# One chain of statistics arithmetic per prepared head group, and query turns at later steps

## The chip, the cores and the metric

The kernel runs on one core of a Trainium2 chip. The metric is the device time of one execution in microseconds; three runs of the kernel before gave 3852.51, 3852.6 and 3854.77 us, median 3852.6. The engines are called by their names in the profile: PE (TensorE), DVE (VectorE), ACT (ScalarE), POOL (GpSimd) and SP (SyncE, which issues the DMAs).

## The reference

The input x is 8 rows of 256 tokens x 256; each row has a context of 1601 x 256. One gated block is computed: attention, added to x with a gate, and then a mixture of experts with a shared expert, added with a second gate. The attention has 8 groups of two query heads of width 128, with one key and one value head per group:

```python
ln_out = _ln(hidden_states, ln_w, ln_b)
q  = _ln(_fp8_linear(ln_out, wq, ...).reshape(b, s, g, hpg, d), qln_w, qln_b)
k  = _ln(_fp8_linear(ln_out, wk, ...).reshape(b, s, g, d), kln_w, kln_b)
v  = _fp8_linear(ln_out, wv, ...)
core = _gqa(q, k, v)                      # tokens look at tokens
qx = _ln(_fp8_linear(ln_out, wqx, ...), qxln_w, qxln_b)
kx, vx = split(cond @ w_kv_x.T)
kx = _ln(kx.reshape(b, sc, g, d), kxln_w, kxln_b)
xout = _gqa(qx, kx, vx)                   # tokens look at the context
cat = concatenate([core, xout])
return (clip(cat / proj_smooth) to fp8) @ wproj.T * scales
```

`_ln` takes mean and variance over the 128 columns of a head and multiplies by the inverse square root of variance plus 1e-5. So for each group and each of 2 x 128 tokens there are five such statistics (two query heads, two cross query heads, one key), and for each of 13 tiles of context tokens one more.

## The kernel before

**Bodies.** The attention runs 64 times over (row, group). One body of 15 steps attends with the group at hand and, between the attention's matmuls, prepares the next group: projections, statistics, normalization, transposes, and the bound of the scores. Each engine has its own instruction stream, written by a class (`PE`, `ACTE`, `DVE`, `Pool`, `SP`) whose `body` goes through the same steps; semaphores join them. In step k, PE issues the scores of tile k + 2, then the step's jobs, then `pv(k)` (probabilities times values); ACT issues the two exps of tile k + 1, then the jobs; DVE makes the low halves `p_lo` of the even tiles and does the jobs; POOL makes the `p_lo` of the odd tiles. An engine works strictly in the order of its stream, so an instruction that waits holds all behind it.

**Jobs.** `STEP_JOBS` says which jobs fall in which step. A job is a group of PE matmuls into one of two slots of PSUM (`work`), taken alternately; the slot is free when the last reader of the job has gone, so a job waits for the readers of the job two before it. The jobs: `SP0`, `SP1` project the row's 2 x 128 tokens (queries, cross queries, key, value); ACT copies the result to `raw_self`, DVE makes `v_lo` and five `bn_stats`. `KV0` to `KV6` project two tiles of context each (`KV6` one, of 65 rows): ACT copies to `raw_k` and `v_hi`, DVE makes `v_lo` and two `bn_stats`. `OT` turns the finished output of the group before (ACT copies it to `catT`). `ST0`, `ST1` turn the normalized queries and keys, ACT and DVE split them into `selfT_hi` and `selfT_lo`. `KT0` (8 tiles) and `KT1` (5) turn the context keys, split into `kxT_hi` and `kxT_lo`. `MS0`, `MS1`, `MX0` to `MX7` multiply queries by keys for the largest score, which DVE reduces (`mx`, then `mx_neg`); `NS` and `NC` turn `mx_neg`, ACT copies it into `selfT_lo`. The next body's scores wait for `NC`.

**Statistics.** `bn_stats` leaves six numbers per column in `stats` (10 columns of tokens, 13 of context). `moments` (L157) makes mean and inverse root from them for many columns at once, with 17 small DVE instructions, the last ten a Newton iteration (`rsqrt`, L145), nearly each waiting for the one before. `norms` (L902) runs it twice in a body. Half 0 has 18 columns: the tokens' ten and context tiles 0 to 7. It is a generator, started in `KV3`, moved on by eight steps in `KV3` and eight in `KV4` (`NORM_JOBS`); `bend` puts one `bent` instruction (the head less its mean times a gain, 128 x 128) behind each of eight steps, and two small instructions then make `norm_bias` (L937, L939). Half 1 has the 5 columns of context tiles 8 to 12 and runs in one go in `KV6`.

**Who uses them.** ACT's `KV6` job ends with ten activations (L692) that scale `raw_self` and add `norm_bias`, five per tile of 128 tokens; `ST0` on PE waits for the first five (`self_norm`). POOL, in step 4, waits for half 0, makes six small key instructions (`key_terms`) and multiplies context tiles 0 to 7 by their inverse roots (L1104); in step 6 it does tiles 8 to 12 after waiting for half 1. `KT0` and `KT1` wait for these.

**Bodies with more work.** In group 0 of rows 1 to 7 the row before is projected in `PJ0` and `PJ1` (steps 5 and 6, 32 matmuls each). In group 1 of rows 0 to 6 DVE normalizes the next row's tokens, one piece (`next(tokens)`) at the end of each step from 5 on. In group 6 of these rows DVE rounds them (steps 3 and 9), POOL sums and subtracts for it (`round_tokens`, steps 4, 8, 10, 11), ACT and DVE split the next context (steps 6, 7, 10, 11), and `XA0`, `XA1` turn the tokens (steps 12, 13).

Of the kernel before, what the change touches and what calls it, by code (L numbers as in the profile page):

```python
# [19 lines left out]
ACT = mybir.ActivationFunctionType  # L20
# [11 lines left out]
G, HPG, D = 8, 2, 128  # L32
CK = H // P
ST = S // P
CT = (SC + P - 1) // P
# [9 lines left out]
SLICES = (0, D, EW, EW + D, QW)  # L45
# [10 lines left out]

STEP_JOBS = {0: ["SP0", "KV0"], 1: ["SP1", "KV1"], 2: ["KV2", "KV3"], 3: ["KV4", "KV5"], 4: ["KV6", "OT"], 5: ["ST0"],
             6: ["ST1", "KT0"], 7: ["MS0"], 8: ["MS1", "KT1"], 9: ["MX0", "MX1"], 10: ["NS", "MX2", "MX3"],
             11: ["MX4"], 12: ["MX5", "MX6"], 13: ["MX7"], 14: ["NC"]}
ROUND_JOBS = {12: ["XA0"], 13: ["XA1"]}  # L60
# [3 lines left out]
KV_TILES = [(2 * j, 2) for j in range(CT // 2)] + [(CT - 1, 1)]  # L64
KT_TILES = [(0, 8), (8, 5)]
# [88 lines left out]
MOMENT_STEPS = 4 + RSQRT_STEPS  # L154
# [18 lines left out]
def attention_block(nc, a, x1_dram, inv_smooth, slots):  # L173

    with ExitStack() as ctx:
# [262 lines left out]
        stat_step = sem("stat_step")  # L438
# [29 lines left out]
        EXP_CREDIT = 2  # L468
        CTX_HI_STEPS, CTX_LO_STEPS = (6, 10), (7, 11)
        DVE_LO = 8  # L470
        POOL_LO = NT - DVE_LO
# [185 lines left out]
        class ACTE(Body):  # L657
# [3 lines left out]
            def job(self, name, jobs):  # L661
# [17 lines left out]
                elif kind == "KV":  # L679
# [4 lines left out]
                    nc.scalar.activation(v_hi[0:r, pp, ST + t0:ST + t0 + n, 0:D], o[:, :, D:2 * D], ACT.Copy).then_inc(kv_evac, 1)  # L684
                    if j == len(KV_TILES) - 1:

                        act.wait_ge(norm_bias_done, self.pr + 1)
                        for st in range(ST):
                            for i, s in enumerate(SLICES):
                                o = raw_self[:, st, s + 1:s + D]  # L690
                                src = bent[:, st, i, 1:D] if i < 4 else o
                                last = nc.scalar.activation(o, src, ACT.Identity, bias=norm_bias[:, st, i:i + 1],  # L692
                                                            scale=rstd[:, st * 5 + i:st * 5 + i + 1])
                            last.then_inc(self_norm[st], 1)
                elif kind == "ST":
# [14 lines left out]
                elif kind == "OT":  # L710
                    self.out_turned(w, free)
                jobs.step()

            def split_ctx(self, c):
# [21 lines left out]
            def body(self, b, g, jobs, attend=True, prep=True, ot=True, phase_a=False, new_row=False, pj=False, parity=None, pair=None):  # L736
# [6 lines left out]
                for k, names in enumerate(steps):  # L743
                    if attend and k + 1 < NT:
                        self.exp(k + 1)
                    if attend and prep and k + 1 == NT:
                        self.exp(0, 1)
                    for name in names:
                        self.job(name, jobs)
                    if attend and phase_a and k in CTX_HI_STEPS:  # L750
                        self.split_ctx(CTX_HI_STEPS.index(k))
# [10 lines left out]
        X_STEPS = 2 * (2 + MOMENT_STEPS) + 2 + ST  # L762
        NORM_JOBS = (3, 4)
        Q_STEPS = 2
        MAG_STEPS = (3, 9)
        STAT_STEPS = 2 * (1 + MOMENT_STEPS)
        class DVE(Body):
# [61 lines left out]
            def job(self, name, jobs):  # L829
# [19 lines left out]
                elif kind == "KV":  # L849
# [8 lines left out]
                    if j == len(KV_TILES) - 1:  # L858
                        for _ in self.norms(last, 1):
                            pass  # L860
                    if t0 + n == KT_TILES[0][1]:
                        self.chain = self.norm_self(last)
                    if j in NORM_JOBS:
                        for _ in range(8):
                            next(self.chain, None)
                elif kind == "ST":
# [34 lines left out]

            def norms(self, last, half, after_mean=None):  # L902

                lo, hi = ((0, 10 + KT_TILES[0][1]), (10 + KT_TILES[0][1], 10 + CT))[half]
                dve, base = self.dve, self.pr * STAT_STEPS + half * (STAT_STEPS // 2)
                n = [0]

                def wait(ins):
                    n[0] += 1
                    ins.then_inc(stat_step, 1)
                    dve.wait_ge(stat_step, base + n[0])
                wait(last)
                yield
                for _ in moments(nc, stats[:, lo:hi], D, mean[:, lo:hi], rstd[:, lo:hi],
                                 [x[:, lo:hi] for x in (st_a, st_b, st_c, st_d)], eps_w[:, lo:hi], wait):
                    if after_mean and n[0] >= 4:
                        next(after_mean, None)  # L920
                    yield
                assert n[0] * 2 == STAT_STEPS

# [9 lines left out]
            def norm_self(self, last):  # L933

                yield from self.norms(last, 0, self.bend())
                by_token = [x[:, 0:10].rearrange("p (t i) -> p t i", i=5) for x in (mean, rstd)]
# [99 lines left out]
        ROUND_STEPS = {4: (0,), 8: (1,), 10: (2,), 11: (3,)}  # L1036
        NORM_TILES = {4: KT_TILES[0], 6: KT_TILES[1]}

        class Pool(Body):
# [41 lines left out]
            def body(self, b, g, jobs, attend=True, prep=True, ot=True, phase_a=False, new_row=False, pj=False, parity=None, pair=None):  # L1081
# [6 lines left out]
                for k, names in enumerate(steps):  # L1088
# [6 lines left out]
                    if prep and k in NORM_TILES:  # L1095

                        t0, t1 = NORM_TILES[k][0], sum(NORM_TILES[k])
                        half = int(t0 > 0)
                        pool.wait_ge(stat_step, self.pr * STAT_STEPS + (half + 1) * (STAT_STEPS // 2))
                        if half == 0:  # L1100
# [810 lines left out]
```

## Time and profile before

| | us |
|---|---|
| median of three runs | 3852.6 |
| the profiled execution | 3849.6 |
| its span | 3847.5 |
| PE busy | 2980.7 (77%) |
| DVE busy | 2955.7 (77%) |
| ACT busy | 2126.6 (55%) |
| POOL busy | 1293.5 (34%) |

The profile is of one execution. The attention fills the time from about 120 to 3480 us, the experts the rest. Times in the views count from the start of the span. In a timeline, a row has the start, the duration, the engine, the line of the kernel, the operation, what it writes and reads, and how many like instructions are merged in it; in square brackets stands how long the engine was idle before it and which instruction ended the wait. PE's ends are modelled, so neighbouring groups of matmuls overlap by some 0.16 us. PEclk is the granted clock of PE as a share of 2.4 GHz, in a stretch.

### The profile page before, as it was taken

To read this page: it belongs to the slowest core of one execution; us is meant where nothing else is said; L and a number is where in the kernel's file an instruction comes from. 1 tells how busy PE (TensorE), PEld (TensorE's weight loads), DVE (VectorE), ACT (ScalarE), POOL (GpSimd) and SP (SyncE) were. 2 spreads that over 40 slices of the span, in tenths; PEclk is the share of its full clock that TensorE was granted. 3 is DMA by queue.
4 is the path that set the end of the run, shared out by engine and by line. 5 is a ranking of instruction groups with operands and counts; after the bars stand their busy time and mean duration, and the time that the engine had idled before them with its cause. 6 is when DMAs were issued, how large, how long until landed. Compare 5 with 4: busy or idle time off the path is not lost. (4 is left out here: it accounts for less than half of the span.)

```text
span 3847.5 us, 82472 instructions
## 1 busy us (share of the span) xinstructions
PE 2980.7 (77%) x27075; PEld 2192.5 (57%) x27075; DVE 2955.7 (77%) x8517; ACT 2126.6 (55%) x4659; POOL 1293.5 (34%) x1400
## 2 busy tenths in 40 slices
PE   0588877788878887887888787888788788885476
PEld 0366656565656665665656565666566566663243
DVE  6688887888788887888788878888788878774322
ACT  0356655565556665666556565665566556662222
POOL 2233343334233332334333333333233433332502
PEclk9899999999999999998999898998999899997799
DMA  5000000000000000000000000000000000002312
GB/s 188 26 7 7 3 15 24 7 6 15 24 4 7 4 21 21 7 3 15 24 7 6 12 24 8 7 3 21 19 7 6 15 12 7 7 7 96 105 35 66
DMA packets 44567, 86.57 MB, mean 22 GB/s; under 512 B 4624, under 2 KB 28560, under 8 KB 43408
## 3 DMA queue, kind: packets, MB, share of 16 engines
q1 hardware_dynamic: 42640, 77.54, 6.0%
q8 instruction: 199, 3.26, 0.4%
q0 software_dynamic: 1536, 4.20, 0.3%
q14 instruction: 192, 1.57, 0.1%
HBM read 69.38 MB, written 12.34 MB: 21 GB/s over the span
## 5 line engine op out<-in xcount | busy, mean ns | idle before, releaser
L1093 POOL TENSOR_TENSOR p_lo<-p_f,p_hi 128x512 f16<-128x512 f32 x448 | 533.7, 1191 | 1671.8 <-ACT p_hi L734 1670.7
L625 PE MATMUL o_ps<-v_hi,p_hi 128*128 128x129 f16 (+1 forms) x3840 | 751.3, 230 | 4.2 <-DVE yo L966 3.8
L627 PE MATMUL o_ps<-v_hi,p_lo 128*128 128x129 f16 (+1 forms) x3840 | 749.0, 229 | 0.0
L626 PE MATMUL o_ps<-v_lo,p_hi 128*128 128x128 f16 (+1 forms) x3840 | 748.3, 228 | 0.0
L733 ACT ACTIVATE p_f<-score 128x512 f32<-128x512 f32 (+1 forms) x960 | 572.4, 596 | 222.9 <-PE score L606 206.5
L734 ACT ACTIVATE p_hi<-score 128x512 f16<-128x512 f32 (+1 forms) x960 | 578.0, 602 | 0.0
L884 DVE TENSOR_REDUCE mx<-work 128x1 f32<-128x802 f32 x512 | 488.6, 985 | 47.2 <-PE work L555 45.3
L535 PE MATMUL work<-wkv_hi,ctx_hi 128*128 128x256 f16 (+3 forms) x1664 | 456.7, 274 | 33.1 <-DVE v_lo L854 32.9
L535 PE MATMUL work<-wkv_lo,ctx_hi 128*128 128x256 f16 (+3 forms) x1664 | 454.8, 273 | 0.0
L535 PE MATMUL work<-wkv_hi,ctx_lo 128*128 128x256 f16 (+3 forms) x1664 | 454.6, 273 | 0.0
L625 PEld LDWEIGHTS o_ps<-v_hi,p_hi 128*128 128x128 f16 (+1 forms) x3840 | 396.0, 103 | 43.0 <-DVE yo L966 4.7
L626 PEld LDWEIGHTS o_ps<-v_lo,p_hi 128*128 128x128 f16 (+1 forms) x3840 | 395.2, 103 | 31.5 <-issue 1.4
L953 DVE TENSOR_TENSOR p_lo<-p_f,p_hi 128x512 f16<-128x512 f32 (+1 forms) x512 | 368.1, 719 | 48.2 <-ACT p_hi L734 40.2
L627 PEld LDWEIGHTS o_ps<-v_hi,p_lo 128*128 128x128 f16 (+1 forms) x3840 | 395.0, 103 | 0.0
L604 PE MATMUL score<-selfT_hi,kxT_hi 128*128 128x512 f16 (+1 forms) x832 | 334.2, 402 | 65.8 <-ACT p_hi L734 39.3
L683 ACT ACTIVATE raw_k<-work 128x256 f32<-128x256 f32 (+1 forms) x448 | 164.6, 367 | 310.1 <-PE work L535 310.1
L605 PE MATMUL score<-selfT_lo,kxT_hi 128*128 128x512 f16 (+1 forms) x832 | 331.8, 399 | 0.0
L606 PE MATMUL score<-selfT_hi,kxT_lo 128*128 128x512 f16 (+1 forms) x832 | 330.6, 397 | 0.0
L555 PE MATMUL work<-kxT_hi,selfT_hi 128*128 128x401 f16 x1024 | 243.8, 345 | 68.8 <-DVE mx L884 45.4
L692 ACT ACTIVATE raw_self<-bent,norm_bias,rstd 128x127 f32<-128x127 f32 x512 | 209.5, 479 | 140.6 <-DVE norm_bias L939 140.6
L1046 POOL TENSOR_TENSOR q_sum<-yo,q_mag 128x1024 f32<-128x1024 bf16 x64 | 160.1, 2501 | 306.9 <-DVE q_mag L780 306.9
L535 PEld LDWEIGHTS work<-wkv_hi,ctx_hi 128*128 128x128 f16 (+1 forms) x1664 | 164.9, 99 | 94.8 <-DVE v_lo L854 64.4
(259 smaller groups left out, 6665.8 us busy)
## 6 DMA issues: line engine op xcount, KB each, us to landing
smooth<-inv_smooth SPq DMA_DIRECT2D x64, 256.0 KB, 3.2
ctx_in<-in_ctxT SPq DMA_DIRECT2D x16, 800.5 KB, 4.3
e_stage<-in_w_gu SPq DMA_DIRECT2D x18, 512.0 KB, 4.9
w_stage<-in_w_self SPq DMA_DIRECT2D x8, 768.0 KB, 6.9
e_stage<-in_w_dn SPq DMA_DIRECT2D x9, 512.0 KB, 4.8
w_stage<-in_w_proj SPq DMA_DIRECT2D x4, 1024.0 KB, 7.2
x_slots<-v_lo SPq DMA_DIRECT2D x1, 2944.0 KB, 11.2
e_xb<-x_slots SPq DMA_DIRECT2D x23, 128.0 KB, 2.1
```

Of the source, the lines that this page charges most:

```text
L535: last = nc.tensor.matmul(o, (ctx_hi, ctx_hi, ctx_lo)[part][:, c, t * P:t * P + r], (wkv_hi, wkv_lo, wkv_hi)[part][:, c, bass.ds(self.wg * ...
L604: nc.tensor.matmul(o, k_hi, q_hi, start=True, stop=False)
L605: nc.tensor.matmul(o, k_hi, q_lo, start=False, stop=False)
L606: nc.tensor.matmul(o, k_lo, q_hi, start=False, stop=True).then_inc(scores_done, 1)
L625: nc.tensor.matmul(o, ph, v_hi[0:r, ap, k, :], start=first and j in (0, 3), stop=False, skip_group_check=True)
L626: nc.tensor.matmul(o[:, 0:D], ph, v_lo[0:r, ap, k, :], start=False, stop=False, skip_group_check=True)
L627: last = nc.tensor.matmul(o, pl, v_hi[0:r, ap, k, :], start=False, stop=final, skip_group_check=True)
L733: nc.scalar.activation(p_f[0:r, k % RING, :], s, ACT.Exp, scale=SCALE)
L734: nc.scalar.activation(p_hi[0:r, k % RING, :], s, ACT.Exp, scale=SCALE).then_inc(exp_done, 1)
L884: nc.vector.tensor_reduce(mx[:, j % 2, 4 + j // 2:5 + j // 2], spans, AX_XY, ALU.max).then_inc(free, 1)
L953: nc.vector.tensor_tensor(p_lo[0:r, k % RING, :], p_f[0:r, k % RING, :], p_hi[0:r, k % RING, :], ALU.subtract)\
L1093: nc.gpsimd.tensor_tensor(p_lo[0:r, m % RING, :], p_f[0:r, m % RING, :], p_hi[0:r, m % RING, :], ALU.subtract).then_inc(plo_pool, 1)
```

## The change

`norms` runs once, over all 23 columns, in one go at the end of `KV6`, with the eight `bent` and the two `norm_bias` instructions in it as before. `STAT_STEPS` is halved; POOL waits for the one chain, and its work on tiles 0 to 7 moves from step 4 to step 5. ACT's ten scalings leave the `KV6` job and become `scale_self`, called in step 5 after the exps of that step (step 6 in the very first body, which has no attention). The jobs move: `SP1` comes before `KV0`; step 5 has no job of the preparation any more; `ST0` goes from step 5 to 6, `ST1` and `KT0` from 6 to 7, `MS0` from 7 to 8 beside `KT1`, `MS1` from 8 to 9, `MX5` from 12 to 11.

```diff
-STEP_JOBS = {0: ["SP0", "KV0"], 1: ["SP1", "KV1"], 2: ["KV2", "KV3"], 3: ["KV4", "KV5"], 4: ["KV6", "OT"], 5: ["ST0"],
-             6: ["ST1", "KT0"], 7: ["MS0"], 8: ["MS1", "KT1"], 9: ["MX0", "MX1"], 10: ["NS", "MX2", "MX3"],
-             11: ["MX4"], 12: ["MX5", "MX6"], 13: ["MX7"], 14: ["NC"]}
+STEP_JOBS = {0: ["SP0", "SP1"], 1: ["KV0", "KV1"], 2: ["KV2", "KV3"], 3: ["KV4", "KV5"], 4: ["KV6", "OT"],
+             6: ["ST0"], 7: ["ST1", "KT0"], 8: ["MS0", "KT1"], 9: ["MS1", "MX0", "MX1"], 10: ["NS", "MX2", "MX3"],
+             11: ["MX4", "MX5"], 12: ["MX6"], 13: ["MX7"], 14: ["NC"]}
...
+        SCALE_STEP = (5, 6)
...
-                    if j == len(KV_TILES) - 1:
-
-                        act.wait_ge(norm_bias_done, self.pr + 1)
-                        for st in range(ST):
...
+            def scale_self(self):
+
+                self.act.wait_ge(norm_bias_done, self.pr + 1)
+                for st in range(ST):
+                    for i, s in enumerate(SLICES):
+                        o = raw_self[:, st, s + 1:s + D]
+                        src = bent[:, st, i, 1:D] if i < 4 else o
+                        last = nc.scalar.activation(o, src, ACT.Identity, bias=norm_bias[:, st, i:i + 1],
+                                                    scale=rstd[:, st * 5 + i:st * 5 + i + 1])
+                    last.then_inc(self_norm[st], 1)
...
+                    if prep and k == SCALE_STEP[0 if attend else 1]:
+                        self.scale_self()
...
-        NORM_JOBS = (3, 4)
-        STAT_STEPS = 2 * (1 + MOMENT_STEPS)
+        STAT_STEPS = 1 + MOMENT_STEPS
...
                     if j == len(KV_TILES) - 1:
-                        for _ in self.norms(last, 1):
+                        for _ in self.norm_self(last):
                             pass
-                    if t0 + n == KT_TILES[0][1]:
-                        self.chain = self.norm_self(last)
-                    if j in NORM_JOBS:
-                        for _ in range(8):
-                            next(self.chain, None)
...
-                for _ in moments(nc, stats[:, lo:hi], D, mean[:, lo:hi], rstd[:, lo:hi],
-                                 [x[:, lo:hi] for x in (st_a, st_b, st_c, st_d)], eps_w[:, lo:hi], wait):
-                    if after_mean and n[0] >= 4:
+                for _ in moments(nc, stats[:], D, mean[:], rstd[:], [x[:] for x in (st_a, st_b, st_c, st_d)], eps_w[:], wait):
+                    if n[0] >= 4:
                         next(after_mean, None)
...
-                yield from self.norms(last, 0, self.bend())
+                yield from self.norms(last, self.bend())
...
-        NORM_TILES = {4: KT_TILES[0], 6: KT_TILES[1]}
+        NORM_TILES = {5: KT_TILES[0], 6: KT_TILES[1]}
...
-                        pool.wait_ge(stat_step, self.pr * STAT_STEPS + (half + 1) * (STAT_STEPS // 2))
+                        pool.wait_ge(stat_step, (self.pr + 1) * STAT_STEPS)
```

## Rows read from the trace of the kernel before

**Rows 1.** The page, part 1: busy time and share of the span.

```profile
PE 2980.7 (77%) x27075; PEld 2192.5 (57%) x27075; DVE 2955.7 (77%) x8517; ACT 2126.6 (55%) x4659; POOL 1293.5 (34%) x1400
```

**Rows 2.** Timeline of PE in one body, from 948.34 us: start, duration, instruction.

```profile
948.34 0.39 PE L604 MATMUL score<-selfT_hi,kxT_hi 128*128 128x512 f16 x1 [0.60 <-ACT selfT_lo L708]
...
965.48 0.30 PE L535 MATMUL work<-wkv_hi,ctx_hi 128*65 128x256 f16 x1 [0.48 <-DVE v_lo L854]
...
969.36 1.03 PE L572 MATMUL work<-identb,ro 128*128 128x128 bf16 x8 [3.03 <-DVE v_lo L854]
...
976.93 1.09 PE L548 MATMUL work<-ident,raw_k 128*128 128x128 f32 x8 [0.42 <-DVE selfT_lo L871]
...
995.89 0.39 PE L604 MATMUL score<-selfT_hi,kxT_hi 128*128 128x512 f16 x1
```

**Rows 3.** Two stretches: length, PE busy (instructions), PEclk, DMA share, GB/s.

```profile
969.30:975.20 5.90, 5.84 (x41) 0.50 0.02 4
975.20:995.90 20.70, 18.68 (x184) 1.00 0.00 1
```

**Rows 4.** Timeline of DVE in that body, and one row of the next.

```profile
961.30 0.19 DVE L163 TENSOR_TENSOR st_a<-stats 128x18 f32<-128x18 f32 x1
...
964.40 0.68 DVE L953 TENSOR_TENSOR p_lo<-p_f,p_hi 128x512 f16<-128x512 f32 x1
...
965.73 0.88 DVE L151 SCALAR_TENSOR_TENSOR rstd<-st_c,rstd 128x18 f32<-128x18 f32 x1
...
968.79 0.18 DVE L939 SCALAR_TENSOR_TENSOR norm_bias<-mean,rstd 128x2 f32<-128x2 f32 x1
...
969.61 0.27 DVE L854 TENSOR_TENSOR v_lo<-work,v_hi 65x128 f16<-65x128 f32 x1
...
970.12 1.74 DVE L163 TENSOR_TENSOR st_a<-stats 128x5 f32<-128x5 f32 x1
...
975.73 0.29 DVE L869 TENSOR_TENSOR selfT_lo<-work,selfT_hi 128x128 f16<-128x128 f32 x1
...
994.42 0.17 DVE L948 TENSOR_SCALAR mx_neg<-mx 128x4 bf16<-128x4 f32 x1
...
1048.65 0.17 DVE L948 TENSOR_SCALAR mx_neg<-mx 128x4 bf16<-128x4 f32 x1
```

**Rows 5.** One stretch: length, DVE busy (instructions), PEclk, DMA share, GB/s.

```profile
975.73:994.59 18.86, 15.72 (x26) 1.00 0.00 1
```

**Rows 6.** Timeline of ACT in the body of 948.34.

```profile
966.53 0.26 ACT L684 ACTIVATE v_hi<-work 65x128 f16<-65x128 f32 x1
969.00 1.64 ACT L692 ACTIVATE raw_self<-bent,norm_bias,rstd 128x127 f32<-128x127 f32 x4 [2.21 <-DVE norm_bias L939]
...
972.85 1.00 ACT L722 ACTIVATE catT<-work 128x1024 f16<-128x1024 bf16 x1
973.76 0.58 ACT L733 ACTIVATE p_f<-score 128x512 f32<-128x512 f32 x1
...
974.71 0.82 ACT L698 ACTIVATE selfT_hi<-work,shift 128x256 f16<-128x256 f32 x2
```

**Rows 7.** Timeline of POOL in that body.

```profile
969.95 1.89 POOL L1104 TENSOR_TENSOR raw_k<-raw_k,rstd 128x1016 f32<-128x1016 f32 x1
```

**Rows 8.** Timeline of PE in the group 6 body before it.

```profile
917.12 1.11 PE L548 MATMUL work<-ident,raw_k 128*128 128x128 f32 x4 [5.10 <-DVE selfT_lo L871]
```

**Rows 9.** Timeline of PE in a group 0 body: the projection of the row before.

```profile
1021.55 3.65 PE L577 MATMUL work<-w_proj,catT 128*128 128x256 f16 x32 [0.90 <-ACT catT L722]
...
1029.29 3.67 PE L577 MATMUL work<-w_proj,catT 128*128 128x256 f16 x32 [1.33 <-DVE selfT_lo L871]
```

**Rows 10.** One stretch of a group 1 body: length, DVE busy, PEclk, DMA share, GB/s.

```profile
1083.55:1086.84 3.29, 3.08 (x11) 1.00 0.00 0
```

**Rows 11.** Timelines of POOL and DVE in a group 6 body.

```profile
908.20 2.12 POOL L1046 TENSOR_TENSOR q_sum<-rq,q_mag 128x1024 f32<-128x1024 bf16 x1 [0.82 <-DVE q_mag L780]
...
942.87 1.66 DVE L839 SCALAR_TENSOR_TENSOR xq_lo<-work,cols,xq_hi 128x256 f16<-128x256 bf16 x4 [1.51 <-ACT xq_hi L672]
```

More of the change, by code:

```diff
@@ L684, in job @@
                     nc.scalar.activation(v_hi[0:r, pp, ST + t0:ST + t0 + n, 0:D], o[:, :, D:2 * D], ACT.Copy).then_inc(kv_evac, 1)
-                    if j == len(KV_TILES) - 1:
-                        act.wait_ge(norm_bias_done, self.pr + 1)
-                        for st in range(ST):
[L689 to L694, printed above, removed]
                 elif kind == "ST":
@@ L900, in job, with norms @@
                 jobs.step()
-            def norms(self, last, half, after_mean=None):
-                lo, hi = ((0, 10 + KT_TILES[0][1]), (10 + KT_TILES[0][1], 10 + CT))[half]
-                dve, base = self.dve, self.pr * STAT_STEPS + half * (STAT_STEPS // 2)
+            def norms(self, last, after_mean):
+                dve, base = self.dve, self.pr * STAT_STEPS
                 n = [0]
@@ L916, in norms @@
                 yield
-                for _ in moments(nc, stats[:, lo:hi], D, mean[:, lo:hi], rstd[:, lo:hi],
-                                 [x[:, lo:hi] for x in (st_a, st_b, st_c, st_d)], eps_w[:, lo:hi], wait):
-                    if after_mean and n[0] >= 4:
+                for _ in moments(nc, stats[:], D, mean[:], rstd[:], [x[:] for x in (st_a, st_b, st_c, st_d)], eps_w[:], wait):
+                    if n[0] >= 4:
                         next(after_mean, None)
                     yield
-                assert n[0] * 2 == STAT_STEPS
+                assert n[0] == STAT_STEPS
             def bend(self):
```

## The prediction

> **What bounds the kernel now.** I read the page first: on the span of 3847.5 us VectorE is busy 77% [rows 1] and the chain that ended last only tells of the experts' part, so I went to the timeline of one preparing body, engine by engine. The body whose second scores start at 948.34 us ends where the next one's start, at 995.89: 47.55 us [rows 2]. The reader is to see three things.
>
> First, TensorE runs without a gap through the projections of steps 0 to 3 and then loses time twice to the same queue: KV6 waits 0.48 us and OT 3.03 us for a `v_lo` of VectorE [rows 2]. VectorE was late because it worked at the first chain of statistics between KV3, KV4 and KV5.
>
> Second, the wait costs twice: behind it the granted clock is 0.50 for 5.9 us (the lower level, 1.2 GHz), and 1.00 from there to the end of the body [rows 3].
>
> Third, from the first query turn on VectorE is the last to finish: between the ST0 job at 975.73 and the `mx_neg` at 994.42 (ending 994.59) it is busy 15.72 of 18.86 us [rows 4, 5], and the next body starts 1.3 us after that `mx_neg` [rows 2, 4]. So a body has an elastic first part, a hand-over (statistics, ScalarE's scaling, ST0), and a VectorE-bound tail. What the change is worth is decided by when the hand-over ends and how tight the tail then runs.
>
> **What goes.** One chain of 17 small VectorE instructions per preparation (the second), about 0.2 us each (L163, L939 and L948 show 0.17 to 0.19) [rows 4], from 970.12 on, and two stalls: its first instruction takes 1.74 us, ending with GpSimd's 1.89 us multiplication that began at 969.95 [rows 4, 7], and an L151 of the other chain takes 0.88 us [rows 4]. In steps 2 and 3 the other chain goes as well, so KV6 and OT no longer wait.
>
> **What comes later, step by step, in the body of 948.34.** SP1 moves before KV0 and costs nothing: steps 0 to 3 hold the same matmuls and TensorE has no gap there. Two self groups of five bn_stats each now precede the rounding of the outputs, where one of them and a context group of two did, so GpSimd's sum and with it `take_outputs` come some 0.6 us later; I allow 0.1 us for that on TensorE.
>
> KV6 starts at 965.48 - 0.48 - 0.16 (the overlap of two neighbouring matmul groups) + 0.1 = 964.95. ScalarE's copy of it ended 1.31 us after its start (966.53 + 0.26) [rows 2, 6], so at 966.25. VectorE's `v_lo` starts then and the chain 0.51 us behind it, the distance of 969.61 and 970.12 [rows 4]: 966.75. The chain's length: its first half took 961.30 to 964.40, 3.10; its second 965.73 to 968.97, 3.24, less the stall of 0.67 (0.88 against the 0.21 from one instruction of a chain to the next) [rows 4]: 5.67, and 0.1 for 23 columns in place of 18. Nothing of GpSimd's lies beside it. So `norm_bias` is there at 972.5 and not at 968.97: 3.5 us late.
>
> ScalarE's ten scalings took 3.85 us (969.00 to 972.85) [rows 6]. Before, the turned output (`catT`) and one exp pair stood between them and ST0's copy (972.85 to 974.71); now these two are done in ScalarE's idle time ahead of the scalings, and exp(7), 0.95 us (973.76 to 974.71), stands there. So ST0's copies start at 972.55 + 3.85 + 0.95 = 977.35 and not at 974.71 [rows 6]: 2.65 us late. ST0 on VectorE moves from 975.73 to 978.4, and KT0, which waits for its slot, from 976.93 [rows 2] to 979.55.
>
> What TensorE does in the meantime: OT, pv(4), scores(7), pv(5), scores(8), which before came after the wait, are done by about 968.9. Then ST0 stands in its queue for `self_norm`, from 968.9 to 974.5. So the 3.03 us hole becomes one of 5.6 us, and pv(6), scores(9) and all later wait behind ST0; ScalarE's exp(7) stands behind its own scalings. The half-clock stretch stays, later. Its cover is that TensorE in this stretch waits for exp(7) anyway (977.35).
>
> The tail. VectorE's instructions from ST0 on are the same 15.72 us. Before, it stood 3.1 us idle among them. In the new order MS0 falls beside KT0's copy and MS1 behind KT1, so two waits for ScalarE's key copies shrink; there remain about 0.85 us for KT1's copy, 0.3 for exp(10), 0.65 for MX2 behind NS and some short ones: 2.5 us. The tail gives back 0.65 us. A usual body: +2.65 - 0.65 = **+2.0 us**. Bounds: with only 1.2 us of waits left in the tail it is +0.7; with TensorE still at the lower clock when it reaches ST1 and KT0 it is +3.4 (KT0's transposes after a long hole, of which the row at 917.12 shows four in 1.11 us, where a full-clock run of eight took 1.09 [rows 2, 8], 1.1 us more for eight, of which I count 0.9, and 0.5 for ST1's five). I take +2.0: the walk goes row by row.
>
> There are 42 such bodies: five in each of seven rows (groups 2, 3, 4, 5, 7), the first body of row 0, and six in the last row. 42 x 2.0 = +84 us.
>
> **The three other bodies of a row** have other work in the hole.
>
> Group 0 of rows 1 to 7 also projects the row before. PJ0 waited for `catT` until 1021.55 and PJ1 for a slot until 1029.29, 3.65 us each [rows 9], and the body ran 6.7 us over a usual one (its `mx_neg` at 1048.65 is 54.23 behind that of 994.42, and 54.23 - 47.55 = 6.7) [rows 4]. Now `catT` comes before the scalings, at 1014.7, PJ0 fills 3.5 us of the hole, and PJ1 follows ST0 while ScalarE is at exp(7). I find KT0's low half 1.0 us later than in the new usual body. Change: 2.0 + 1.0 - 6.7 = -3.7, seven times: -26 us.
>
> Group 1 of rows 0 to 6 normalizes the next row's tokens on VectorE, a piece at the end of every step from 5. Piece one, the 3.29 us from 1083.55 to 1086.84 [rows 10], stood behind ST0; now it runs while VectorE waits for ST0. This body is VectorE-bound to the end: ST0 2.6 late, less 3.3, less some 0.7 of stalls: -1.4, seven times: -10 us.
>
> Group 6 of rows 0 to 6 rounds and splits the next row. Here the change adds a collision: GpSimd's sum for the tokens, 2.12 us at 908.20 [rows 11], waits in step 4 ahead of the key work and now falls on the start of the chain, which it holds as it held L163 before. I put `norm_bias` at 910.6, ST0 done on VectorE at 917.5 and KT0 at 917.6, 0.5 us behind the 917.12 of now [rows 8]. Behind it the second chain and its stalls are gone, and MX5 now precedes the split of the context, so the turned tokens need not wait and the idle 1.51 us before 942.87 [rows 11] closes. I count -3.4, between -1 and -4.5, seven times: -24 us.
>
> The first body, with no attention beside it, has the later scaling and no second chain: +2 us.
>
> **Sum.** +84 - 26 - 10 - 24 + 2 = +26 us on the profiled execution's 3849.6, 3875.6. The median of the runs, 3852.6, lies 3.0 above it; carried over, **3878 us**.
>
> **Rivals.**
>
> *The tail closes up (faster).* The removed chain and its stalls leave VectorE free before ST0, and if the new order of the eight MX jobs feeds it without a hole, a usual body costs +0.7: 42 x 0.7 = +29, with the other bodies' -58 comes to -29: 3824 us. It decides at +1.4 a body, where 42 bodies just pay for the 21 others. For it: 3.1 us idle in the tail are there to be had. Against it: each of the waits that I left has a queue order behind it.
>
> *The cold hole reaches KT0.* A hole of 5.6 us, and another short one before exp(7): if the clock stays at 0.5 until KT0 is done, +3.4 a body: 143 - 58 = +85: 3938 us. For it: in the rows a stretch at half clock lasts 5.9 us behind a hole of 3.03 [rows 2, 3]. Against: ST0, pv(6), scores(9) and ST1 stand between the hole and KT0 and take up part of the stretch.
>
> *The two halves cancel.* At +1.2 to +1.6 a body the sum is within 8 us of zero: 3853 us.
>
> *VectorE time is what counts.* 17 instructions x 0.2 plus 2.2 us of stalls are 5.6 us in each of 64 preparations: 358 us, 3494 us. Against it, VectorE idles when the chain would be in the way, and the hand-over moves out, not in. The Trainium skill (VectorE: DVE Perf Modes, "Rules for kernel authors") advises for chained instructions to lower their number, since each pays its pipeline flush; by that rule alone this rival would be the answer. The trace agrees on the price (0.2 us for each however few columns), not that it stands on the path.
>
> **Chances.** Forecast 0.46 (it holds +8 to +60), cold hole 0.13, cancelling 0.14, tail closes up 0.24, VectorE time 0.03. A measurement of this kernel tells 0.2%, 7.7 us, from no change. Faster by more: 0.27; within: 0.14; slower by more: 0.59. Of the range 8 in 10: the lower end takes in most of the closing tail, 3826; the upper goes half way to the cold hole, 3922. The likeliest case's own range is 3861 to 3912.
>
> **What would show it.** Right: OT follows KV6 without a wait; a TensorE hole of 5 to 6 us ends at ST0 and is put down to ScalarE's `raw_self`; `norm_bias` 3 to 4 us later in its body; usual bodies of 49.0 to 50.0 us; the group 0 body some 3 to 4 us shorter; no L163 above 1 us but in group 6. Wrong: usual bodies under 48.9 us (the tail closed up), or KT0 at half clock and bodies above 50.5 us; ST0 reached less than 1.5 us late would mean that I mis-sized the hand-over.

## The result, and the profile after

The changed kernel takes **3947.7 us** (median of 4 runs, 3945.4 to 3951.2), the kernel before beside it 3852.6 (3847.2 to 3854.8): 1.025 times as long, 95% interval 1.0232 to 1.0268, 95 us more. The forecast was 3878, range 3826 to 3922: the direction held, the size did not.

The span grew from 3847.5 to 3944.0 us, by 96.5. The page, part 1:

```profile
PE 3007.9 (76%) x27075; PEld 2178.6 (55%) x27075; DVE 2700.3 (68%) x7429; ACT 2136.5 (54%) x4659; POOL 1323.7 (34%) x1400
```

Against [rows 1] VectorE does 1088 instructions and 255 us less, and the kernel is slower: that time was not on the path. Where it went is read from the bodies, each measured from one final maximum (`mx` of 128x4, once a body) to the next:

| bodies | number | forecast, us | measured, us |
|---|---|---|---|
| usual | 42 | +84 (2.0 each) | +132.5 (3.16 each) |
| group 0, rows 1 to 7 | 7 | -26 | -17.6 |
| group 1, rows 0 to 6 | 7 | -10 | +13.7 |
| group 6, rows 0 to 6 | 7 | -24 | -31.2 |
| first body | 1 | +2 | +0.6 |
| sum | | +26 | +98 |

(The measured sum ends with the last body's maximum; 1.5 us come back behind it.)

TensorE in the body that answers to the one of [rows 2]; it runs from 973.48 to 1023.75, 50.27 us where it was 47.55:

```profile
973.48 0.39 PE L605 MATMUL score<-selfT_hi,kxT_hi 128*128 128x512 f16 x1 [0.60 <-ACT selfT_lo L699]
...
990.76 0.61 PE L573 MATMUL work<-identb,ro 128*128 128x128 bf16 x8
...
999.78 1.33 PE L543 MATMUL work<-ident,raw_self 128*128 128x128 f32 x5 [5.49 <-ACT raw_self L712]
...
1002.66 0.61 PE L605 MATMUL score<-selfT_hi,kxT_hi 128*128 128x512 f16 x1 [0.26 <-ACT p_hi L736]
...
1004.73 1.09 PE L549 MATMUL work<-ident,raw_k 128*128 128x128 f32 x8 [0.32 <-DVE selfT_lo L869]
...
1008.19 0.72 PE L549 MATMUL work<-ident,raw_k 128*128 128x128 f32 x5 [0.83 <-DVE kxT_lo L877]
...
1011.96 0.52 PE L556 MATMUL work<-kxT_hi,selfT_hi 128*128 128x401 f16 x2 [0.99 <-DVE mx L887]
...
1023.75 0.39 PE L605 MATMUL score<-selfT_hi,kxT_hi 128*128 128x512 f16 x1
```

OT (L573) follows KV6 without the 3.03 us wait, and a hole of 5.49 us stands ahead of ST0 (L543). KT0 (the first L549) starts 31.25 us into the body, before 28.59: the hand-over costs 2.66. From KT0 to the next body it is 19.02, before 18.96: the tail gave back nothing. In it KT1 waits 0.83 us, and MX1 0.99 us for the reduction of MS1 (L887).

The stretch behind that hole and the rest of the body (length; busy time of PE, of its weight loads, of DVE, ACT and POOL, each with its instructions; granted clock; DMA share; GB/s):

```profile
999.80:1003.60 3.80, 3.54 (x20) 2.67 (x21) 0.08 (x1) 3.80 (x11) 2.18 (x3) 0.52 0.01 2
1003.60:1023.70 20.10, 17.20 (x165) 11.35 (x163) 17.24 (x26) 11.94 (x24) 4.96 (x6) 1.00 0.00 1
```

As in [rows 3], TensorE comes out of the hole at the lower level (0.52, 1.2 GHz) and is at 1.00 for the rest.

VectorE, ScalarE and GpSimd in that body, against [rows 4, 6, 7]:

```profile
991.96 0.20 DVE L163 TENSOR_TENSOR st_a<-stats 128x23 f32<-128x23 f32 x1
...
997.49 0.18 DVE L935 SCALAR_TENSOR_TENSOR norm_bias<-mean,rstd 128x2 f32<-128x2 f32 x1
...
1003.52 0.29 DVE L867 TENSOR_TENSOR selfT_lo<-work,selfT_hi 128x128 f16<-128x128 f32 x1 [5.25 <-ACT selfT_hi L692]
...
1011.22 0.68 DVE L887 TENSOR_REDUCE mx<-work 128x2 f32<-128x512 f32 x1
1011.93 0.88 DVE L891 TENSOR_SCALAR mx_neg<-mx 128x4 bf16<-128x4 f32 x1
```

```profile
997.70 1.64 ACT L712 ACTIVATE raw_self<-bent,norm_bias,rstd 128x127 f32<-128x127 f32 x4 [4.29 <-DVE norm_bias L935]
...
1002.51 0.82 ACT L689 ACTIVATE selfT_hi<-work,shift 128x256 f16<-128x256 f32 x2
```

```profile
1011.63 1.15 POOL L1089 TENSOR_TENSOR p_lo<-p_f,p_hi 128x512 f16<-128x512 f32 x1 [2.54 <-ACT p_hi L736]
```

The chain (L163 to L935) runs through in 5.7 us with no stall; ScalarE waits 4.29 for it. In the tail the `mx_neg` of the own scores (L891), 0.17 us where nothing is beside it, takes 0.88: it starts inside GpSimd's 1.15 us and ends with it, at 1012.8. VectorE from ST0 to the last `mx_neg`, to set beside [rows 5]:

```profile
1003.52:1022.45 18.93, 16.17 (x149) 10.53 (x147) 16.73 (x26) 11.34 (x22) 5.04 (x6) 1.00 0.00 1
```

Its waits fell from 3.14 to 2.20 us (18.93 less 16.73), but the same 26 instructions are busy for 16.73 us where they were for 15.72: 0.7 us more in that `mx_neg` and 0.4 in a `p_lo` at 1004.51, which takes 1.08 us beside GpSimd's 1.25 us multiplication of 1003.80 (0.1 less elsewhere).

Two of the other bodies. TensorE in a group 0 body (the projections that [rows 9] show before):

```profile
1042.94 3.65 PE L578 MATMUL work<-w_proj,catT 128*128 128x256 f16 x32
...
1050.15 0.77 PE L543 MATMUL work<-ident,raw_self 128*128 128x128 f32 x5 [2.22 <-ACT raw_self L712]
1050.75 5.32 PE L578 MATMUL work<-w_proj,catT 128*128 128x256 f16 x32
```

PJ0 fills the hole and shortens it to 2.22 us. PJ1 behind it takes 5.32 us where it took 3.67, at a granted clock of 0.68, and the body 53.10 us. That is so in two of the seven; in the other five PJ1 keeps its time and the body takes 51.43 us, as in the row before this one:

```profile
620.18 3.66 PE L578 MATMUL work<-w_proj,catT 128*128 128x256 f16 x32
```

TensorE and VectorE in a group 1 body:

```profile
1125.20 0.85 PE L556 MATMUL work<-kxT_hi,selfT_hi 128*128 128x401 f16 x2 [3.29 <-DVE mx L887]
...
1135.94 0.52 PE L556 MATMUL work<-kxT_hi,selfT_hi 128*128 128x401 f16 x2 [2.21 <-DVE mx L882]
```

```profile
1108.60 1.79 DVE L166 TENSOR_SCALAR x_mean<-x_tmp 128x2 f32<-128x2 f32 x1
...
1124.46 0.68 DVE L887 TENSOR_REDUCE mx<-work 128x2 f32<-128x512 f32 x1
...
1129.94 1.89 DVE L882 TENSOR_REDUCE mx<-work 128x1 f32<-128x802 f32 x2 [1.93 <-PE work L556]
```

The piece of token work that fell into the hole stalls 1.6 us in L166 beside a GpSimd multiplication (1.88 us from 1108.43), at no cost: VectorE still waits 1.87 us for ST0 behind it. Later MX1 waits 3.29 us for MS1's reduction, which stands behind another piece; the matmuls behind MX1 are late, and VectorE, which I had taken for busy to the end, idles 1.93. From ST0 to the last `mx_neg`, before and after:

```profile
1082.56:1112.00 29.44, 17.41 (x162) 11.00 (x160) 27.28 (x70) 12.20 (x24) 5.87 (x6) 1.00 0.00 1
1112.87:1141.21 28.34, 20.26 (x149) 11.96 (x147) 24.81 (x60) 11.24 (x22) 4.97 (x6) 0.82 0.00 1
```

VectorE is busy 2.5 us less and waits 1.4 us more (3.53 for 2.16). TensorE, at 1.00 before, has a granted clock of 0.82 here: behind MX1's hole it is at 0.51 for 4.7 us. And ST0 comes 37.7 us into this body where it came after 34.1, 3.6 us late.

### The profile page after: what moved, and what is told of

Read it like the earlier page. It is cut to its first block and busy times, and to the rows that moved or that the text cites. A ratio compares the mean times of both kernels' runs of the same rounds, so it can differ in the third digit from the quotient of the medians.

```text
span 3944.0 us, 80313 instructions
## 1 busy us (share of the span) xinstructions
PE 3007.9 (76%) x27075; PEld 2178.6 (55%) x27075; DVE 2700.3 (68%) x7429; ACT 2136.5 (54%) x4659; POOL 1323.7 (34%) x1400
## 5 line engine op out<-in xcount | busy, mean ns | idle before, releaser
L626 PE MATMUL o_ps<-v_hi,p_hi 128*128 128x129 f16 (+1 forms) x3840 | 737.5, 227 | 7.9 <-DVE yo L962 4.4
L628 PE MATMUL o_ps<-v_hi,p_lo 128*128 128x129 f16 (+1 forms) x3840 | 737.0, 227 | 0.0
L627 PE MATMUL o_ps<-v_lo,p_hi 128*128 128x128 f16 (+1 forms) x3840 | 735.3, 226 | 0.0
L949 DVE TENSOR_TENSOR p_lo<-p_f,p_hi 128x512 f16<-128x512 f32 (+1 forms) x512 | 378.9, 740 | 48.8 <-ACT p_hi L736 45.1
L543 PE MATMUL work<-ident,raw_self 128*128 128x128 f32 x640 | 144.9, 382 | 350.3 <-ACT raw_self L712 349.6
L556 PE MATMUL work<-kxT_hi,selfT_hi 128*128 128x401 f16 x1024 | 258.0, 345 | 133.3 <-DVE mx L887 79.6
L543 PEld LDWEIGHTS work<-ident,raw_self 128*128 128x128 f32 x640 | 113.2, 201 | 406.6 <-ACT raw_self L712 352.7
```

What stands on the lines that cost most here:

```text
L626: nc.tensor.matmul(o, ph, v_hi[0:r, ap, k, :], start=first and j in (0, 3), stop=False, skip_group_check=True)
L627: nc.tensor.matmul(o[:, 0:D], ph, v_lo[0:r, ap, k, :], start=False, stop=False, skip_group_check=True)
L628: last = nc.tensor.matmul(o, pl, v_hi[0:r, ap, k, :], start=False, stop=final, skip_group_check=True)
L949: nc.vector.tensor_tensor(p_lo[0:r, k % RING, :], p_f[0:r, k % RING, :], p_hi[0:r, k % RING, :], ALU.subtract)\
```

## The experiments

Two theories to begin with. H: the loss is the hand-over, the time at which the one chain ends. T: it is the new order of the jobs from ST0 on. A third, C, is the half clock behind the hole. In the diffs a minus is the kernel that is named as the start. Each run was timed beside the kernel before, whose medians lie between 3848.5 and 3852.6 us, so a difference from the changed kernel's 3947.7 is good to some 4 us.

**The table alone.** Start: the kernel before.

```
-STEP_JOBS = {0: ["SP0", "KV0"], 1: ["SP1", "KV1"], ..., 5: ["ST0"], 6: ["ST1", "KT0"], 7: ["MS0"], 8: ["MS1", "KT1"], ...
+STEP_JOBS = {0: ["SP0", "SP1"], 1: ["KV0", "KV1"], ..., 6: ["ST0"], 7: ["ST1", "KT0"], 8: ["MS0", "KT1"], 9: ["MS1", ...
```

> The kernel before with the new job table alone: two chains, the first still moved on in KV3 and KV4, the scalings still in ACT's KV6 job, POOL in steps 4 and 6. Theory H (the hand-over: the one chain behind KV6 makes the scalings and ST0 late, and that is the loss): without the late chain the loss is gone, 3840 to 3870 us. Theory T (the tail: MS1 beside MX0 and MX1 makes MX1 wait for MS1's maximum, 1 us in a usual body and 3 us in group 1, and mx_neg meets POOL): the loss comes with the table, 42 x 1 + 14 x 2.5 = 77, so 3905 to 3945 us.

Measured: 3951.8 us, ratio 1.0272 (1.0255 to 1.0289). H as stated falls: the table alone costs 103 us, as much as the whole change. TensorE in the body that starts at 972.44:

```profile
993.60 1.03 PE L572 MATMUL work<-identb,ro 128*128 128x128 bf16 x8 [3.17 <-DVE v_lo L854]
...
999.82 0.71 PE L542 MATMUL work<-ident,raw_self 128*128 128x128 f32 x5
...
1002.81 1.09 PE L548 MATMUL work<-ident,raw_k 128*128 128x128 f32 x8 [0.41 <-DVE selfT_lo L871]
...
1010.04 0.52 PE L555 MATMUL work<-kxT_hi,selfT_hi 128*128 128x401 f16 x2 [0.99 <-DVE mx L889]
```

OT waits as before. ST0, in step 6 instead of 5, starts 27.38 us into the body, behind scores(8), which stand behind the late OT and then wait 0.61 us for exp(6); KT0 comes at +30.37, 1.78 later than in [rows 2]. From KT0 on it is 19.02 us with the same 0.99 us of MX1 and the same 0.88 of `mx_neg`: the tail of the changed kernel, to the hundredth. So the tail belongs to the table, and so does part of the hand-over.

**The old turns with the one chain.** Start: the changed kernel; ST0 to MX7 back at their old steps.

```
-             6: ["ST0"], 7: ["ST1", "KT0"], 8: ["MS0", "KT1"], 9: ["MS1", "MX0", "MX1"], ... 11: ["MX4", "MX5"], 12: ["MX6"],
+    5: ["ST0"], 6: ["ST1", "KT0"], 7: ["MS0"], 8: ["MS1", "KT1"], 9: ["MX0", "MX1"], ... 11: ["MX4"], 12: ["MX5", "MX6"],
```

> The changed kernel with one chain at the end of KV6, but ST0 to MX7 in their old steps (ST0 in 5, ST1 and KT0 in 6, MS0 in 7, MS1 and KT1 in 8); SP1 stays ahead of KV0. H: chain and scalings stand ahead of ST0 as before, and pv(5) and scores(8) now wait behind it as well: 3945 to 3990 us. T: the tail's old order gives its loss back, 3870 to 3905 us.

Measured: 3983.1 us, 1.0354 (1.0336 to 1.0371), 35 above the changed kernel: H's side. The hole is longer:

```profile
1005.18 1.33 PE L543 MATMUL work<-ident,raw_self 128*128 128x128 f32 x5 [7.08 <-ACT raw_self L712]
```

Yet the usual bodies are shorter than the changed kernel's by 33 us in all; group 0 loses 44 (58.2 us a body against 51.9, PJ0 no longer in the hole) and group 6 23. So the four corners are 3850 (two chains, old table), 3952 (two chains, new table), 3983 (one chain, old turns) and 3948 (both new). The edits don't add: each moves ST0 out by itself, and together they move it hardly further, while the new table puts work into the hole that the chain makes.

**A longer and a shorter chain.** Start: the changed kernel, with another number of Newton rounds (three small instructions each) in the statistics chain alone. The shorter one leaves out the third round.

```
-        STAT_STEPS = 1 + MOMENT_STEPS
+        STAT_NEWTON = 5        # the second kernel: 2
+        STAT_STEPS = 1 + MOMENT_STEPS + 3 * (STAT_NEWTON - NEWTON)
```

> The changed kernel with five Newton rounds in the chain in place of three: six more small DVE instructions of 0.21 us, 1.3 us, in each of 64 chains; same result. H: the chain is on the path in nearly every body, +1.1 to +1.4 us x 63 = +70 to +90 us over the changed kernel, 4018 to 4038 us. T: the chain has slack, under +20 us, below 3968 us.

> The kernel after with two Newton rounds instead of three in the statistics chain (three small instructions, 0.65 us, fewer in each preparation; the third round of those reciprocal roots is left out). Theory H (the end of the one chain sets the body's length, as the longer chain's +88 us for +1.3 us says): -0.65 x 64 = -40 us, 3895 to 3915. Rival (behind it another limit stands close, ScalarE's exp(7) or the tail, so that time taken off is not given back): 3930 to 3955.

Measured: 4036.1 us with 1.3 us more, +88 on the changed kernel, where 64 x 1.3 is 83; 3909.0 with 0.65 us less, -39, where 64 x 0.65 is 42. TensorE's total wait at ST0 (total, times, longest), long and short:

```profile
PE work L543 <- ACT raw_self L712: 434.3, 64, 10.5
```

```profile
PE work L543 <- ACT raw_self L712: 306.2, 64, 8.5
```

In the changed kernel it is 349.6. In the sum the chain's end is on the path in both directions and at its full price: H's mechanism is shown, for the kernel that has the new table. It is not so in every body: the shorter chain takes 35 us off the usual ones, 6 and 3 off groups 0 and 1, and group 6 grows by 6.

**MS1 one step earlier.** Start: the changed kernel.

```
-             ... 8: ["MS0", "KT1"], 9: ["MS1", "MX0", "MX1"], ...
+             ... 8: ["MS0", "KT1", "MS1"], 9: ["MX0", "MX1"], ...
```

> The changed kernel with MS1 in step 8 behind KT1 in place of step 9 ahead of MX0. H alone: the wait of MX1 is one of many in the tail and another takes its place, 3930 to 3950 us. T: MX1's wait of 0.99 us goes in 42 usual bodies, and group 1's hole of 3.3 us, with the half-clock stretch behind it, in seven: 3860 to 3890 us. Both at work: in between, some 3905 us.

Measured: 3905.9 us, 1.0151 (1.0134 to 1.0168), -42. MX0 and MX1 now run as one group without a wait:

```profile
998.95 0.39 PE L561 MATMUL work<-selfT_hi 128*128 128x256 f16 x2
...
1000.61 1.11 PE L556 MATMUL work<-kxT_hi,selfT_hi 128*128 128x401 f16 x4
```

Of the 42, 40 come from the usual bodies and 8 from group 1; groups 0 and 6 lose 7. But the step took away more than that wait. The `mx_neg` of the own scores now stands ahead of GpSimd's operation and is no longer held (count, busy us, mean ns, idle before):

```profile
L891 DVE TENSOR_SCALAR mx_neg<-mx 128x4 bf16<-128x4 f32 x64 | 10.9, 171 | 2.2
```

What of the 42 belongs to the wait, and what to that stall, the next run tells. Group 1 is only 1.1 us a body better: its 3.29 us were not its whole trouble.

**The stall of the own `mx_neg`.** Start: the changed kernel; GpSimd works on 32 of 512 columns of tile 11; most of that tile's low half is left out.

```
-    nc.gpsimd.tensor_tensor(p_lo[0:r, m % RING, :], p_f[0:r, m % RING, :], p_hi[0:r, m % RING, :], ...
+    n = 32 if m == 11 else Q
+    nc.gpsimd.tensor_tensor(p_lo[0:r, m % RING, 0:n], p_f[0:r, m % RING, 0:n], p_hi[0:r, m % RING, 0:n], ...
```

> The kernel after with GpSimd's p_lo of tile 11 cut to 32 of its 512 columns (most of that tile's p_lo is left out), so that no GpSimd operation stands beside mx_neg of the own scores. Theory S (the 0.88 us of that mx_neg are a stall beside GpSimd's 1.15 us operation, and it stands on the path of MX0 and MX1's maxima, MX2 and NS): mx_neg takes 0.18 us, usual bodies 0.6 to 0.7 us shorter, 3945 -> 3900 to 3915. Theory M (MX1's wait for MS1's reduce and KT1's wait are what the tail loses): within 12 us of after, 3935 to 3955.

Measured: 3919.1 us, 1.0179 (1.0162 to 1.0196), -29: S, at somewhat less than its price. The groups of that instruction in the kernel before, the changed one and this one:

```profile
L893 DVE TENSOR_SCALAR mx_neg<-mx 128x4 bf16<-128x4 f32 x64 | 19.3, 302 | 2.2
```

```profile
L891 DVE TENSOR_SCALAR mx_neg<-mx 128x4 bf16<-128x4 f32 x64 | 47.1, 737 | 2.2
```

```profile
L891 DVE TENSOR_SCALAR mx_neg<-mx 128x4 bf16<-128x4 f32 x64 | 10.9, 170 | 2.2
```

The change made it longer, 302 to 737 ns in the mean; without a neighbour it is 170. The 36 us of VectorE that go (47.1 less 10.9) are worth 29. An earlier `p_lo` for TensorE is not the reason: no wait of TensorE in the changed kernel is for GpSimd's `p_lo`. MX1 still waits 0.99 us here, so the two runs can be set side by side: of the usual bodies' 40 us with MS1 moved, 21 come with the stall alone, and the other 19 with the wait. No run takes the wait away and leaves the stall.

**TensorE kept busy in the hole.** Start: the changed kernel.

```
+                    if j == 0:            # ahead of ST0's wait for self_norm
+                        for i in range(8 if self.pj else FILL):      # FILL = 44
+                            nc.tensor.matmul(w[:, 0:256], ident16[:], w_proj[:, i % 4, :], start=True, stop=True)
```

> The kernel after with 44 filler matmuls of 256 columns (8 in the group 0 body) on TensorE between scores(8) and ST0's wait, into ST0's own slot and overwritten by ST0. They fill the 5.5 us hole with some 4.8 us of work. Theory C (the half clock behind the hole reaches ST1, KT0, PJ1 and the pv between them): ST1 and KT0 run at 0.71 and 1.09 us in every usual body, 0.4 to 1.0 us less per usual body, 3945 -> 3905 to 3930. Theory T (the tail's order alone, the clock is covered by exp(7)): the same as after within 10 us, 3938 to 3958.

Measured: 3985.0 us, 1.0348 (1.0331 to 1.0365), +37, which neither theory said. The filler did its work: ST0 is at full clock, as KT0 was in the quoted body without it:

```profile
1180.86 0.77 PE L547 MATMUL work<-ident,raw_self 128*128 128x128 f32 x5 [0.57 <-ACT raw_self L716]
...
1183.74 0.39 PE L609 MATMUL score<-selfT_hi,kxT_hi 128*128 128x512 f16 x1 [1.44 <-ACT p_hi L740]
...
1185.82 1.09 PE L553 MATMUL work<-ident,raw_k 128*128 128x128 f32 x8 [0.71 <-DVE selfT_lo L873]
```

What the clock gave, the waits for exp(7) and for VectorE took: 1.44 and 0.71 us where the quoted body of the changed kernel has 0.26 and 0.32. The usual bodies other than group 4 are not shorter but 4 us longer in sum. In group 0, with 8 fillers, PJ1 takes 3.66 us in all seven bodies, and they are 3 us shorter in sum. 32 us of the loss lie in group 4 of rows 0 to 6, 4.6 us a body, and 7 in three of the group 6 bodies. Group 4, in row 2, begins with 3.13 us in which TensorE waits for nothing that the profile shows, and then works at 0.50 for 5 us. It is the second pass of the loop over groups 2 to 5, whose program the filler made longer. The kernel before has such an idle of some 3 us too, ahead of group 1 in six of the rows. That the program's loading is the cause is argued, not shown. C falls for the usual bodies.

**An earlier chain for the tokens.** Start: the changed kernel; a second kernel also has MS1 in step 8.

```
-        STAT_STEPS = 1 + MOMENT_STEPS
+        CHAIN_STEPS = {"SP1": 1, "KV1": 5, "KV3": 4, "KV5": 6}     # steps of the tokens' chain behind each job
+        STAT_STEPS = 2 * (1 + MOMENT_STEPS)
+                lo, hi = ((0, 10), (10, 10 + CT))[half]
```

> The kernel after, table and place of the scalings kept, but with two chains again: one for the ten token columns alone, started in SP1 and moved on in KV1, KV3 and KV5, and one for the thirteen context columns behind KV6. Theory H (what the change loses is the time at which norm_bias is there, behind KV6): norm_bias is done before KV6, the hole ahead of ST0 is under 1.5 us, KT0 4 to 6 us earlier in its body than after; usual bodies 45 to 47 us; the whole 3690 to 3780, under the kernel before. Theory T (the new table costs by itself): the hole closes but bodies stay at 47.5 to 49 us because the tail (19.0 us from KT0 on) grows or VectorE's split chain delays KV6 and OT: 3820 to 3900.

> The same with MS1 moved to step 8, behind KT1. If the two losses add up, as much again is gained as in the kernel with MS1 in step 8 alone (42 us, 0.6 to 0.9 us a body): 3650 to 3740. If the earlier hand-over lets KT1 and MS1 come free of waits by itself, no more than 15 us under the other.

Measured: 4247.5 us, 1.1026 (1.1008 to 1.1045), and 4215.3, 1.0944 (1.0926 to 1.0962). Both theories are wrong by hundreds. VectorE, GpSimd and TensorE at the chain's new place:

```profile
1050.40 1.14 DVE L165 TENSOR_TENSOR st_c<-stats 128x10 f32<-128x10 f32 x1
1051.57 2.04 DVE L166 TENSOR_SCALAR mean<-st_a 128x10 f32<-128x10 f32 x1
```

```profile
1050.32 1.18 POOL L1097 TENSOR_TENSOR p_lo<-p_f,p_hi 128x512 f16<-128x512 f32 x1
1051.46 2.11 POOL L1054 TENSOR_TENSOR ro<-q_sum,q_mag 128x1024 bf16<-128x1024 f32 x1
```

```profile
1056.64 0.28 PE L626 MATMUL o_ps<-v_hi,p_hi 128*128 128x129 f16 x1 [4.93 <-DVE yo L970]
```

The chain's first instructions now stand beside GpSimd's rounding of the outputs: L165 ends with one GpSimd operation (1051.5), L166 with the next (1053.6). VectorE's `take_outputs` stands behind them, and TensorE's pv waits 4.93 us for it. `norm_bias` is there 25.9 us into the body, later than with the one chain (24.2). TensorE's waits of the whole execution (total, times, longest) show the exchange:

```profile
PE work L543 <- ACT raw_self L712: 64.3, 57, 3.8
PE o_ps L626 <- DVE yo L970: 312.5, 65, 5.1
```

The wait at ST0 falls from 349.6 us to 64.3, as H had it, and the one for `yo`, 4.4 us in the changed kernel, grows to 312.5; 180.3 us more are for VectorE's `p_lo`. How much of this is the stalls and how much the chain's place ahead of `take_outputs`, no run separates. MS1 in step 8 takes 32 us off again.

**Both by body.** The new order only where a body has other work for the hole.

```
+                self.late = phase_a or pj        # in every engine's body
-        names = [n for n in STEP_JOBS.get(k, []) if ...
+        names = [n for n in (LATE_JOBS if phase_a or pj else STEP_JOBS).get(k, []) if ...
```

> The new table, the one chain and the late scalings only in the bodies that have other work for the hole (group 0 with its projections, group 6 with the next row's split, and the first body); the other bodies keep the table, the two chains and the scalings of the kernel before. If the loss and the gain belong to the bodies in which the two traces show them: usual bodies 47.5 to 47.8 and group 1 63 us as before, group 0 about 51.5 to 52 and group 6 about 59.8 as after; 7 x (-2.5) + 7 x (-4.5) = -49 on the kernel before: 3790 to 3815. If the gain of groups 0 and 6 hangs on what the body ahead of them hands over (its order of slots, its clock), less than 20 of the 49 come: 3830 to 3855.

Measured: **3820.1 us** beside 3850.2, 0.9921 (0.9906 to 0.9937): faster than both. It is between the two expectations, 28 to 30 us of the 49. The bodies against the kernel before: group 0 -17.4 us (the changed kernel: -17.6), group 6 -19.6 (-31.2), group 1 +5.2, usual +2.0, first +2.0. What is missing in group 6: row 0 has the 59.7 us of the changed kernel, the six other rows 61.7. Granted clock of a group 6 body of row 0, from ST0 on and around MX1, and of one of row 1, ahead of MX1 and around it:

```profile
496.00:500.50 4.50, 4.24 (x22) 3.23 (x20) 1.27 (x4) 4.50 (x10) 2.40 (x3) 0.50 0.01 2
509.00:514.00 5.00, 4.62 (x42) 2.68 (x42) 4.89 (x9) 2.58 (x4) 1.84 (x2) 1.00 0.27 108
913.00:924.00 11.00, 7.14 (x56) 4.35 (x54) 9.29 (x13) 7.94 (x16) 7.36 (x6) 0.97 0.14 39
924.00:928.00 4.00, 3.56 (x22) 2.13 (x23) 3.77 (x7) 0.00 (x0) 0.84 (x2) 0.58 0.41 166
```

In both MX1 waits about 1.35 us for VectorE. In row 0 the half clock has its stretch at ST1 and KT0, where VectorE is waited for anyway, and MX1 runs at 1.00. In row 1 the clock is up earlier and falls again (0.58) over MX1, pv and scores, which are on the path: 2 us.

## Why the prediction was wrong, step by step

**What goes** was right: no wait at KV6 and OT, one chain without a stall, 255 us less of VectorE.

**The hand-over** was right to 0.04 us. Into the body, forecast and measured: `norm_bias` done +24.16 and +24.19, ST0's copies on ScalarE +29.01 and +29.03, ST0 on VectorE +30.06 and +30.04, KT0 +31.21 and +31.25. The hole was to be 5.6 us and is 5.5. That this end is on the path is shown by the longer and the shorter chain.

**The tail is the step that failed**: "The tail gives back 0.65 us". It gave back -0.06. Of its two terms the waits were not too small: I put 2.5 us, and VectorE waits 2.20. The other, "VectorE's instructions from ST0 on are the same 15.72 us", was wrong: they take 16.73. In the new order GpSimd's `p_lo` of tile 11 falls on the own `mx_neg`, whose mean over the bodies goes from 302 to 737 ns; taking the whole stall away brings 29 us. I had looked for such stalls where the change removes them, and not where it sets them. With it goes a wait of TensorE's that I did not see: MS1, now directly ahead of MX0 and MX1, holds the slot that MX1 needs until VectorE has reduced it, 0.99 us. Stall and wait together are worth 42 us (MS1 a step earlier removes both). In the quoted body the stretch from ST0 on, 18.93 us, is 18.56 without the stall and 18.38 without both; the forecast had 18.22. 0.71 x 42 = 30 us of the miss.

**Group 1** was the second: -10 forecast, +13.7 measured, 24 us. "This body is VectorE-bound to the end" held before. In the quoted body I had ST0 2.6 us late and then 4.0 us less of VectorE; ST0 came 3.6 us late, VectorE was busy only 2.5 us less behind it, and its waits grew by 1.4: 1.93 us in one piece stand behind the late MX1 and the half clock after it. This is read from the rows of one body; MS1 a step earlier gave back only 8 of the 24 us, so the rest stays open.

**Usual bodies beyond the quoted one.** 3.16 less 2.72 is 0.44 us, 18 us in all. Some 3 us of it are group 2 in two rows, whose SP0 and SP1 begin at a lower clock: here one of them (0.66) and those of the quoted body (1.00):

```profile
709.40:714.40 5.00, 5.00 (x37) 3.82 (x38) 3.33 (x10) 1.74 (x4) 1.81 (x1) 0.66 0.12 27
974.20:976.90 2.70, 2.70 (x35) 2.48 (x34) 1.44 (x8) 1.18 (x3) 1.16 (x1) 1.00 0.07 24
```

These two bodies take 52.2 us, five others of group 2 50.8 to 51.0; row 0 begins at a lower clock in both kernels. For the rest the half clock at ST1 and KT0 (1.27 and 1.23 us in some bodies) was the candidate; the filler removed it, and in sum the bodies stayed as long. It is not settled.

**Groups 0 and 6** had the right sign: -17.6 for -26 and -31.2 for -24. In group 0 I had PJ1 at 3.65 us; in two of the seven bodies it took 5.32 at the lower clock, and these two are 1.67 us longer than the other five: 3.3 of the 8.4 us missing. The other 5 us are 0.7 a body, as much as the tail misses in a usual body. Group 6 gained 4.5 us a body, the end of the range I had given it.

**The rivals.** *Cold hole* named nearly the right time, 3938, by chance: KT0 of the quoted body ran at 1.00. *Tail closes up* fell: the quoted body's tail is 0.06 us longer, and the usual bodies all grew. *VectorE time is what counts* fell too: 17 instructions fewer in each preparation, and 95 us more. The Trainium skill (VectorE: DVE Perf Modes, "Rules for kernel authors") advises to lower the number of chained instructions. That speaks of what the engine spends, and the trace bears it out with 255 us less of VectorE; what a kernel gains by it hangs on where the instructions stood.

## What to carry to other kernels

Joining two chains into one at the later place takes work off an engine and moves the result out; a late hand-over costs its full delay, so ask what waits for the first half's result before merging. When steps are moved, do not carry an engine's busy time over: look at what each small VectorE instruction then stands beside on GpSimd, and walk the ring of slots, where a job that now stands next to its successor makes it wait for the engine that empties the slot. And where bodies differ, take the new order only in those that have work for the hole: here that turned +95 us into -30.

## What the runs showed of the hardware

- An operation of a few columns on VectorE was held by a GpSimd operation beside it to the latter's end: 0.17 to 0.88 us (L891), 0.17 to 1.79 and 2.04 (L166), 1.14 (L165). By the Trainium skill (SBUF — State Buffer, "SBUF: two separate sides") certain VectorE operations and GpSimd share a pair of ports as an exclusive lock for the whole instruction; the traces agree. In a chain of tiny instructions each can be caught anew: with the early chain two in a row were, by two GpSimd operations.
- The clock's fall costs nothing or much by where it lands: nothing that a filler could give back in sum at ST0 to KT0 in the usual bodies, 1.7 us in a group 0 body with PJ1 at the lower level, 2.0 in a group 6 body.
- Filling the hole with 44 matmuls raised the mean granted clock of the execution from 0.920 to 0.950 and made it 37 us slower.
